# Moving the second batch's key and query preparation into the first FFN, and the second token choice one unit up

## The diff under test

The last batch's tokens and statistics for the first FFN are issued ahead of `up0(0)`, its norm and router one unit sooner, and all steps of the second token choice one unit sooner. The second batch's tokens, statistics, centering, norm, keys and queries (with copies and parts) are spread over units 22 to 31 of the FFN, and left out of the second attention, except for its values (`value1(1)`), which stay at unit 20 there.

```diff
--- before.py
+++ after.py
@@ -736,6 +736,7 @@
             x1_of[b] = add("x1", aux=1, b=b)
 
         tokens_a, stat_a, center_a, norm_a, key_a, query_a = prepare1(0)
+        tokens_b, stat_b, center_b, norm_b, key_b, query_b = prepare1(1)
 
         def begin(f):
             f()
@@ -753,19 +754,21 @@
         out1()
         out2()
         out3()
-        up0(0)
         tokens_f()
         stat_f()
+        up0(0)
         for r in range(IN_ATTENTION // TWO, 2 * E):
             fetch(r)
-        between = {0: [center_f], 2: [router_f], 13: [lambda: x1(0)], 15: [center_a], 17: [lambda: begin(key_a)],
-                   19: [lambda: begin(query_a)], 21: [lambda: x1(1)], 23: [lambda: turn_band(1)]}
-        behind = {1: [norm_f], 9: [lambda: acc_in(0)], 12: [q_cleared], 13: [tokens_a, stat_a],
+        between = {0: [center_f], 1: [router_f], 13: [lambda: x1(0)], 15: [center_a], 17: [lambda: begin(key_a)],
+                   19: [lambda: begin(query_a)], 21: [lambda: x1(1)], 23: [lambda: turn_band(1)],
+                   25: [center_b], 27: [lambda: begin(key_b)], 29: [lambda: begin(query_b)]}
+        behind = {0: [norm_f], 9: [lambda: acc_in(0)], 12: [q_cleared], 13: [tokens_a, stat_a],
                   15: [lambda: add("first_place"), lambda: acc_in(1)],
                   16: [norm_a], 18: [lambda: qk_parts("key", 0)], 20: [lambda: copies(0)], 21: [lambda: qk_parts("query", 0)],
-                  22: [lambda: turn_band(0)], 25: [lambda: turn_band(2)]}
+                  22: [lambda: turn_band(0), tokens_b, stat_b], 25: [lambda: turn_band(2), norm_b],
+                  28: [lambda: qk_parts("key", 1)], 30: [lambda: copies(1)], 31: [lambda: qk_parts("query", 1)]}
         for k in range(len(choose) // 2):
-            behind.setdefault(3 + k, []).extend(choose[2 * k:2 * k + 2])
+            behind.setdefault(2 + k, []).extend(choose[2 * k:2 * k + 2])
         v_constants = {}
 
         def v_ones(z):
@@ -941,7 +944,7 @@
             if b + 1 < B:
                 at(BATCH * (b + 1) + 6, lambda b=b: back1(b))
                 at(BATCH * (b + 1) + 7, lambda b=b: finish1(b))
-                for n, f in prepare1_steps(b + 1):
+                for n, f in prepare1_steps(b + 1) if b else [(20, lambda: value1(1))]:
                     (behind if n in (1, 2, 5, 9) else at)(BATCH * b + n, f)
                 for n, f in route2(b):
                     (behind if n in (12, 13, 17, 18, 20) else at)(BATCH * (b + 1) + n, f)
```

## The program it belongs to

```python
h = _layernorm(x) * (1 + cb) + sb                 # "f" norm of layer 0
probs = softmax(einsum('ntd,ed->nte', h, gate_w)) # router
g, m = top_k(probs.transpose(0, 2, 1), 128)       # token choice: 128 of 512 tokens per expert
h = gelu(xin @ w1[e]) @ w2[e]                     # xin = h[batch, m]
out = zeros.at[batch, m].add(g * h)
x = x + gb * out
h = _layernorm(x) * (1 + ca) + sa                 # "a" norm of layer 1
q, k, v = h @ w_q.T, h @ w_k.T, h @ w_v.T         # 16 heads of width 8
q, k = rope(q), rope(k)
scores = q k^T + q rel^T                          # causal, softmax, values
```

## Where the time went without the edit

| what | value |
|---|---|
| median of 3 runs | 1816.12 us (1816.05 to 1820.46) |
| the profiled execution: time, span | 1806.88 us, 1805.1 us |
| granted TensorE clock, mean | 0.967 of full |
| TensorE matmul busy | 1604.0 us (89%) |
| VectorE busy | 1076.1 us (60%) |
| ScalarE busy | 700.8 us (39%) |
| GpSimd busy | 848.0 us (47%) |

### Profiler output for the unedited kernel

The page is one execution under the profiler, slowest core; times in us unless marked ns, Lnnn a source line. Parts: engine busy times, 40 slices in busy tenths (PEclk is TensorE's granted clock), DMA queues, the critical chain, the costliest instruction groups (busy, mean ns, idle before and its releaser), DMA issues.

```text
span 1805.1 us, 81110 instructions
## 1 busy us (share of the span) xinstructions
PE 1604.0 (89%) x37004; PEld 1258.8 (70%) x37004; DVE 1076.1 (60%) x2271; ACT 700.8 (39%) x1135; POOL 848.0 (47%) x802
## 2 busy tenths in 40 slices
PE   6789999999999988888997898999999899978993
PEld 4566666666666666677885676777777777768993
DVE  3657676767688865538426466665656666544334
ACT  2344444443434433345542243433333343434441
POOL 2556555656555546527767153424233243015552
PEclk9999999999999999999998899999999999989997
DMA  9800000000000000043254424323241413026886
GB/s 301 270 23 3 6 5 3 8 3 8 3 8 3 8 5 17 14 138 42 63 103 52 91 46 94 67 62 81 47 92 44 89 46 91 18 75 171 232 226 189
DMA packets 102062, 128.52 MB, mean 71 GB/s; under 512 B 12533, under 2 KB 80761, under 8 KB 100488
## 3 DMA queue, kind: packets, MB, share of 16 engines
q1 hardware_dynamic: 81112, 103.52, 21.7%
q0 software_dynamic: 15808, 16.93, 4.8%
q10 hardware_dynamic: 4800, 2.89, 0.6%
HBM read 91.70 MB, written 54.07 MB: 81 GB/s over the span
## 4 chain that ended last, share of the span: by engine, by line
PE 59%; DVE 17%; POOL 11%; issue 7%; ACT 3%; DMA 2%; POOLq 0%; ACTq 0%; SPq 0%; DVEq 0%
PE psum L1204 55%; DVE colmax L1950 3%; POOL rope_b L2249 2%; DVE ctx_sum L1962 2%; POOL rope_a L2247 2%; DVE colmax L2059 2%; DVE rowmax L1957 2%; DVE raw L1907 2%; POOL arena L2299 1%; ACT prob L1660 1%; PE psum L1538 1%; POOL added_rows L2324 1%; POOL ffw L2263 1%; DVE rowmax L2067 1%; ACT arena L1677 1%
## 5 line engine op out<-in xcount | busy, mean ns | idle before, releaser
L1204 PE MATMUL psum<-arena 128*32 128x32 f32 (+8 forms) x10296 | 571.6, 251 | 27.8 <-issue 24.8
L1204 PEld LDWEIGHTS psum<-arena 128*32 128x32 f32 (+3 forms) x10296 | 451.0, 126 | 105.5 <-issue 66.5
L1677 ACT ACTIVATE arena<-psum 128x1024 f32<-128x1024 f32 (+1 forms) x192 | 169.3, 882 | 304.5 <-PE psum L1204 300.6
L1204 PE MATMUL psum<-prob,ffw 128*32 128x128 f32 x5120 | 206.1, 280 | 26.4 <-DVE rowmax L1957 24.2
L1692 ACT COPY ctx_sum<-psum 128x384 f32<-128x384 f32 x128 | 61.2, 478 | 400.3 <-PE psum L1204 359.0
L2059 DVE TENSOR_REDUCE colmax<-psum 128x256 bf16<-128x768 f32 (+2 forms) x160 | 178.2, 1114 | 57.1 <-PE psum L1204 54.1
L1950 DVE TENSOR_REDUCE colmax<-psum 128x512 bf16<-128x2048 f32 (+2 forms) x96 | 168.0, 1750 | 64.9 <-PE psum L1204 64.9
L2299 POOL TENSOR_TENSOR arena<-ctx_sum 128x256 f32<-128x256 f32 x128 | 94.6, 739 | 215.4 <-DVE ctx_sum L1962 203.8
L1204 PEld LDWEIGHTS psum<-prob,ffw 128*32 128x32 f32 x5120 | 139.1, 111 | 73.1 <-DVE rowmax L1957 54.1
L2067 DVE TENSOR_REDUCE rowmax<-psum 128x2 bf16<-128x256 f32 (+1 forms) x192 | 97.8, 509 | 137.4 <-PE psum L1204 136.5
L1660 ACT ACTIVATE prob<-psum 128x2048 f32<-128x2048 f32 (+3 forms) x128 | 158.6, 1239 | 10.9 <-PE psum L1204 10.0
(11 more groups left out here) (248 smaller groups left out, 2553.0 us busy)
## 6 DMA issues: line engine op xcount, KB each, us to landing
sent<-in_empty SPq DMA_DIRECT2D x9, 2112.0 KB, 41.5
arena<-in_down_pack SPq DMA_DIRECT2D x39, 320.0 KB, 3.3
arena<-qk_parts SPq DMA_DIRECT2D x96, 128.0 KB
arena<-in_up_pack SPq DMA_DIRECT2D x39, 258.0 KB, 3.1
q_copies<-arena SPq DMA_DIRECT2D x32, 256.0 KB
prob<-q_copies SPq DMA_DIRECT2D x128, 64.0 KB
qk_parts<-arena SPq DMA_DIRECT2D x16, 384.0 KB, 4.4
arena<-sent SPq DMA_DIRECT2D x39, 132.0 KB, 2.9
```

What stands on the lines that cost most here:

```text
L1204: return pe.matmul(o, lhsT, rhs, start=start, stop=stop, skip_group_check=True)
L1677: act.activation(probs_of(i)[:, :, h0 * P:(h0 + nh) * P], slot(n)[:, 0:(i + 1) * W].rearrange("p (j c) -> p j c", c=W), ACT.Exp, scale=HD1 ...
```

## Expected

TensorE was taken to bound the FFN except its wait for the choice, VectorE's key and query work the early second attention; -9.4 - 2 + 2.3 + 1.5 = about -8 us gave 1808 us, range 1801 to 1815.

## On the chip

Run time stayed within half a per cent, down by 0.35%.

| kernel | median | runs | ratio to the kernel before, 95% interval |
|---|---|---|---|
| before | 1814.92 us | 20 | |
| changed | 1808.3 us | 20 | 0.9965 [0.9952, 0.9979] |

The change takes 0.35% off, some 6 us. One of the 29 executions of the kernel before in the experiments further down took 7467.55 us at a granted clock of 0.185, and the ratios leave it out. The ratios are not the quotients of the medians shown, from which they differ by up to 0.001. The profiled execution of the changed kernel took 1803.02 us (span 1801.2), that of the kernel before 1806.88 us (span 1805.1). Single executions of one kernel differ by 13 to 17 us from lowest to highest, so the two profiles are compared by stretches that hold the same work, not by their ends.

A forecast was written before the change was run, and what follows sets the result against it.

The forecast's parts named there:

- The second group: Second attention, group holding the second batch's query and end of its keys: falls from 31.0 to the next group's 21.5, -9.4 us.
- The first group: Second attention, the group before that one: loses its token, norm and key steps, some 2 us by estimate.
- TensorE's four short steps in the FFN: Full first FFN: four more TensorE steps, each near the 0.44 us of four transposes or twice that, +2.3 us.
- The split of the query: Between last FFN eviction and first attention maximum: the query's last split, 2.2 us, costs +1.5, partly hidden behind GpSimd's memset.
- The first half of the change: First FFN: choice and its waiting transpose both move one unit up; TensorE's wait of about 8 us stays, 0 us.
- The way to the other side: Attention group stays long for unit order or fallen TensorE clock, FFN additions and GpSimd delay paid in full: about 1822 us.
- seam: Last FFN eviction to first attention maximum, where the query's last split now stands: +1.5 us.

## Looking back

### Why the prediction was right, and where its terms were off

Predicted were 1808 us (1801 to 1815) and a gain of about 8 us; measured were 1808.3 us, 0.9965 [0.9952, 0.9979] of the kernel before, some 6 us. The main mechanism was foreseen. That the time came within 0.3 us is luck: the terms below missed by 2.9 us one way and 6.6 the other, and the kernel before stood at 1814.92 us over 20 executions, not at the 1816.12 of three from which the prediction started.

The main cause of the outcome, shown: VectorE's key and query work for the second batch left the second group of the second attention, where TensorE waits for VectorE's maxima. That group fell from 30.95 to 18.98 us. With this half of the change alone the kernel took 1807.41 us (0.9967 [0.9945, 0.9989]). With 18 VectorE products that nobody reads, 12.9 us in all, at the places that the work had left, and no work added to another engine, the changed kernel took 1811.65 us (1.0002 [0.9983, 1.0021]) and the group 26.89 us. Within the group TensorE waited 10.3 us for maxima before, 0.4 in the changed kernel and 6.7 with these products. VectorE's time so brings back 7.9 of the group's 12.0 us; what holds the other 4 is open.

Term by term, in us:

- The second group, -9.4 predicted: -12.0. The mechanism was right, the size too small. The measure was the neighbour without such work, the third group with its 21.52 us, and the second group was taken to come down to that. It comes lower: in the changed kernel, with the clock at 1.00 in both, the second group takes 18.98 us and the third 21.41; with the second half alone it is 20.15 and 21.30. So in these executions the third group is longer by itself. Its lower clock before (0.89) isn't the reason, as at 1.00 it is as long.
- The first group, -2: -1.4. Its tokens, statistics, norm and key steps are gone, but its granted clock was lower than before (0.66 over 25 us, 0.80 over 26 us before). Whether that took the missing 0.6 us isn't shown: with the tokens of the last batch ahead of the first unit and nothing else changed, the group took 26.23 us at a clock of 0.87, longer than the 24.66 of the kernel before at 0.80.
- TensorE's four short steps in the FFN, +2.3: +5.5. This is the term that was mis-sized most. Four steps at 0.44 us or twice that give 1.8 to 3.5 us, and 2.3 was taken. Their own time came to 3.0 us; what I left out are 1.5 us of waits that they bring to an engine which works in order, and 1.0 us at the last eviction. From unit 22 to 23 the FFN takes 1.44 us more and from 25 to 26 1.35 more, where the transposes of the tokens and of the norm wait for VectorE to copy another result (the table of relative positions) out of the PSUM bank that they share, 0.8 and 0.7 us; the key and query projections cost 0.85 and 0.87; and the last eviction comes 1.01 us later, since VectorE's query copies (2.53 us) stand ahead of it.
- The split of the query, now between the last eviction of the FFN and the first maximum of the attention, +1.5: +1.2.
- The first half of the change (the last batch's tokens, statistics, norm and router, and the second token choice, sooner), 0: +2.8 up to the eviction of unit 12, and this step of the prediction was wrong. The reason given for it held: the wait of TensorE for the end of the choice stayed at 7.7 us and only moved. What I had missed is that the half also puts the transposes of the tokens ahead of the first unit's products. With this order alone put into the kernel before, the choice was loaded 1.64 us later (20.57 after the last `out_proj` eviction in place of 18.93). The other 1.1 of the 2.8 us are a granted clock that came back later behind the wait. Of that, 0.5 us showed also in the kernel with the second half alone, whose steps are those of the kernel before up to this point, so this much comes without the change; whether the rest does is open. With the whole first half alone the kernel took 1816.08 us, 1.0030 [1.0011, 1.0050] of the kernel before. Beside the second half its cost does not show in the whole time: 0.9965 with both halves, 0.9967 without the first.

The way to the other side that the prediction named, 1822 us with the group staying long for its order or its clock, did not happen: the group fell by 12.0 us.

The terms predicted come to -7.6 us, those measured in the pair of profiles to -3.9. That is 2.9 us more gained than predicted (second group and seam), 6.6 less (FFN steps, first half, first group). The medians moved by 6.6 us, between the two, with an interval of 4 to 9 us that leaves room for both. The pair of profiles can't say where the other 2.7 us lie, as its untouched stretches differ by 6.5 us each way.

Open: the two halves do not add up. Alone they stand at 1.0030 and 0.9967 (product 0.9997), together at 0.9965. The gap of 0.0032 is as large as the uncertainty of the three ratios together (0.0032, an estimate from their intervals), so it may be chance. If it is not, the start of the attention is where to look. In the one profiled execution of each kernel VectorE waited there for GpSimd's memset, and the first group was longest where that wait was longest:

| kernel | wait for the memset | first group |
|---|---|---|
| before | 3.07 us | 24.66 us |
| whole first half alone | 6.40 | 29.54 |
| only the tokens and statistics ahead of the first unit | 5.44 | 26.23 |
| second half alone | 3.70 | 23.46 |
| changed | 1.46 | 23.26 |
| changed, with the 18 products (two of them, 1.4 us, in this group) | 4.29 | 26.42 |

No run tests this.

### What to carry to other kernels

Work of an engine costs by where it stands in that engine's order: 12.9 us of VectorE time cost most of the change's gain between maxima that TensorE waited for. In the FFN, where TensorE is full, the same kind of work showed only at the end, where it stood ahead of the last eviction and the first maximum (1.0 and 1.2 us). Before moving short steps onto an in-order engine that is full, add their waits for the shared buffer to their own time: here steps of 3.0 us brought 1.5 us of waits. A neighbour without the work that is to go is a rough measure of what will be left: here it was off by 2.5 us. And when a change has two halves, time them apart: here one half gave everything and the other cost 0.3% when alone.

### What the runs showed of the hardware

- The same wait did not cost the same. In each of the six kernels TensorE idled 7.7 us for the choice and then did the same products. From the cast of the chosen slots to the next eviction it took 5.55 us in the kernel before and 6.07 with the second half alone. In the four kernels with the last batch's tokens ahead of the first unit it took 6.62 (nothing else changed), 6.54 (whole first half alone), 6.67 (changed) and 6.55 us (changed, with the 18 added VectorE products). The granted clock came back sooner or later. Rows of two microseconds, in the kernel before and in the changed one, starting some 1.4 us after the wait's end:

```profile
860.00:862.00 2.00, 2.00 (x6) 1.64 (x5) 0.00 (x0) 0.84 (x3) 2.00 (x1) 0.50 0.00 0
862.00:864.00 2.00, 2.00 (x17) 1.83 (x17) 0.00 (x0) 1.39 (x4) 1.84 (x2) 0.93 0.00 0
```

```profile
851.40:853.40 2.00, 2.00 (x6) 1.63 (x5) 0.00 (x0) 0.88 (x3) 2.00 (x1) 0.50 0.38 110
853.40:855.40 2.00, 2.00 (x10) 1.73 (x8) 0.00 (x0) 1.47 (x4) 1.84 (x2) 0.50 0.04 7
855.40:857.40 2.00, 2.00 (x15) 1.95 (x15) 0.29 (x1) 0.00 (x0) 1.39 (x3) 0.85 0.13 33
```

  The clock is back at 0.93 in the second row of the first and only in the third of the second. The Trainium skill, page "TensorE: Matmul & The Clock Gate", Part 1, calls the number of slow products at a start run-variable. The first two numbers agree, as those two kernels have the same steps up to this point and still differ by 0.52 us. So a difference of about half a microsecond behind such a wait is no evidence about a change. That all four others lie between 6.5 and 6.7 us can be the order of their steps or chance; there is one profiled execution of each.
- In the changed kernel an accumulating indirect transfer held GpSimd for 1.56 us in the median, and one that only gathers for 0.97 us. A row of each:

```profile
899.80 0.94 POOL L2315 DMA_INDIRECT arena<-token_rows,slot_token  x1 [0.30 <-issue]
...
923.18 1.56 POOL L2327 DMA_INDIRECT added_rows<-arena,slot_token  x1 [7.37 <-DMA added_rows<-arena,slot_token]
```

  The last row shows what GpSimd's queue can lose on top: 7.37 us of waiting for an earlier transfer to land, with the DMA engines 0.87 busy in the 10 us from 910.
